# Gated cross-attention and BitNet FFN: P kept in float32 with one float32 product with V, and the second Hadamard transform's butterflies on one engine

**Trace summary.** One profiled execution on the slowest core, in us unless ns is written; L12 is line 12 of the kernel. 1 busy time (PEld: TensorE's weight loads), 2 busy tenths in 40 slices (PEclk: granted clock), 3 DMA queues, 4 the chain that ended last, 5 costly groups with the idle time before them and its releaser, 6 DMA issues.

```text
span 3130.2 us, 65429 instructions
## 1 busy us (share of the span) xinstructions
PE 2569.0 (82%) x21830; PEld 1369.2 (44%) x21830; DVE 2241.2 (72%) x3795; ACT 1767.9 (56%) x2525; POOL 1738.3 (56%) x998
## 2 busy tenths in 40 slices
PE   4778888888888988888888888988888888888874
PEld 0344444444444444444444444444444444444442
DVE  6677777777777677777776777776777777677754
ACT  2656566556555555556555555555555556555661
POOL 0456566555556555556555656555656555656562
PEclk9789898898889899888988888898888889888887
DMA  5421121122112122111122111122112122111110
GB/s 171 113 62 41 36 48 41 42 52 52 32 42 50 34 52 53 32 46 43 37 53 52 33 45 48 33 52 53 32 46 48 32 52 52 33 45 48 25 25 7
DMA packets 132451, 147.85 MB, mean 47 GB/s; under 512 B 16624, under 2 KB 115696, under 8 KB 130800
## 3 DMA queue, kind: packets, MB, share of 16 engines
q1 hardware_dynamic: 132080, 143.06, 18.0%
HBM read 33.69 MB, written 8.39 MB: 13 GB/s over the span
## 4 chain that ended last, share of the span: by engine, by line
PE 39%; issue 33%; DVE 16%; POOL 8%; ACT 3%; POOLq 0%; DVEq 0%; DMA 0%; SPq 0%; ACTq 0%
PE psS L944 4%; PE psA L922 4%; PE psS L945 4%; PE psC L1091 4%; DVE neg_max L619 3%; POOL hb L506 3%; DVE hb L725 3%; POOL P_hl L517 2%; PE psO L965 2%; PE psA L874 2%; PE psC L1061 2%; PE psO L967 2%; PE psO L966 2%; PE psA L875 2%; PE psA L876 2%
## 5 line engine op out<-in xcount | busy, mean ns | idle before, releaser
L517 POOL TENSOR_TENSOR P_hl<-P,P_hl 128x1024 f16<-128x1024 f32 x512 | 1130.1, 2208 | 1127.5 <-ACT P_hl L829 1087.5
L819 ACT ACTIVATE P<-psS,shift 128x512 f32<-128x512 f32 x1024 | 705.0, 689 | 711.9 <-PE psS L945 702.0
L619 DVE TENSOR_REDUCE neg_max<-psA 128x1 f16<-128x512 f32 x1024 | 684.4, 685 | 90.0 <-PE psA L922 74.4
L922 PE MATMUL psA<-qk 64*128 64x512 f16 x1024 | 398.3, 425 | 284.2 <-DVE neg_max L619 181.5
L829 ACT CAST P_hl<-P 128x1024 f16<-128x1024 f32 x512 | 535.4, 1046 | 43.1 <-ACT P L819 5.5
L965 PE MATMUL psO<-v_hi,P_hl 128*128 128x65 f16 x4096 | 540.2, 206 | 0.0
L967 PE MATMUL psO<-v_hi,P_hl 128*128 128x65 f16 x4096 | 533.8, 204 | 0.0
L966 PE MATMUL psO<-v_lo,P_hl 128*128 128x64 f16 x4096 | 533.7, 203 | 0.0
L965 PEld LDWEIGHTS psO<-v_hi,P_hl 128*128 128x128 f16 x4096 | 416.9, 105 | 153.7 <-issue 58.6
L944 PE MATMUL psS<-q,k 128*128 128x512 f16 x1024 | 440.9, 431 | 51.9 <-issue 50.4
L966 PEld LDWEIGHTS psO<-v_lo,P_hl 128*128 128x128 f16 x4096 | 416.8, 106 | 119.0 <-issue 47.6
(11 more groups left out here) (149 smaller groups left out, 4049.4 us busy)
## 6 DMA issues: line engine op xcount, KB each, us to landing
k<-qk SPq DMA_DIRECT2D x384, 128.0 KB, 2.4
q<-qk SPq DMA_DIRECT2D x384, 128.0 KB, 2.4
xt<-in_x SPq DMA_DIRECT2D x32, 256.0 KB, 2.7
ct<-in_ctx SPq DMA_DIRECT2D x32, 256.0 KB, 2.8
out_y<-z SPq DMA_DIRECT2D x32, 256.0 KB, 2.0
hb<-in_w_gateT SPq DMA_DIRECT2D x4, 1024.0 KB, 6.4
hb<-in_w_upT SPq DMA_DIRECT2D x3, 1024.0 KB, 4.8
hb<-in_w_downT SPq DMA_DIRECT2D x3, 1024.0 KB, 5.0
```

Source lines behind the costliest of these rows:

```text
L517: G.tensor_tensor(P_hl[:, h % 2, 1, part, :], P[:, c % 2, :].rearrange("p (t i) -> p t i", t=2), P_hl[:, h % 2, 0, part, :], ALU.subtract) ...
L619: V.tensor_reduce(neg_max[:, h, it:it + 1], psA[:, u % A_BANKS, :], AX.X, ALU.max, negate=True).then_inc(a_free, 1)
L819: S.activation(P[:, c % 2, (jt % 2) * N:(jt % 2 + 1) * N], psS[:, u % S_BANKS, :], ACT.Exp, bias=shift[:]).then_inc(p_done, 1)
L922: mm(out, qk[rows, 0, h // 2, 128 * it:128 * it + 128], qk[rows, 2, h // 2, :], start=True, stop=True).then_inc(a_filled, 1)
```

**Starting point.**

| | before |
|---|---|
| time, median of 3 runs | 3133.9 us (3129.24 to 3138.55) |
| span of the profiled execution | 3130.2 us |
| TensorE busy (matmul) | 2569.0 us (82%) |
| VectorE busy | 2241.2 us (72%) |
| ScalarE busy | 1767.9 us (56%) |
| GpSimd busy | 1738.3 us (56%) |
| matmuls P x V (L965 to L967), 3 x 4096 | 203 to 206 ns each, pipelined |
| GpSimd low part of P (L517), 512 | 1130.1 us |
| ScalarE high part of P (L829), 512 | 535.4 us |
| butterflies, VectorE L725 / GpSimd L506, 128 each | 303.2 / 368.0 us |

**Reference program.**

```python
q = einsum('oc,bcn->bon', Wq, layernorm(x));  k, v = split(einsum('oc,bcm->bom', Wkv, ctx))
attn = softmax(einsum('bhdi,bhdj->bhij', q, k), axis=-1)        # per head 512 x 512
out = einsum('bhij,bhdj->bhid', attn, v)                        # no scale on q k
x = x + tanh(g_xattn) * (Wout @ out + bout)
h = layernorm(x)
gate, up = h_bitlinear(h, w_gate), h_bitlinear(h, w_up)         # 512 -> 2048
x = x + tanh(g_ffn) * h_bitlinear(silu(gate) * up, w_down)      # 2048 -> 512
# h_bitlinear(x, w) = act_quant(fwht(x)) @ ternary(w).T, fwht normalized over the last axis
```

**Patch.** P is kept in float32 for two whole heads, V (with its column of ones) too. Each of the four query tiles of a key tile now has one float32 matmul in place of three float16 ones, and the first of a head opens the PSUM bank. The rounding of P on ScalarE, its low part on GpSimd and the low part of V on VectorE are gone; ScalarE's copy alone frees V's bank. GpSimd makes both halves of all four butterfly stages of the second Hadamard transform.

```diff
-        zeros = sb("zeros", [1, NT * (D + 1)], F16)
-        v_hi = sb("v_hi", [128, 2, NT, H, D + 1], F16)
-        v_lo = sb("v_lo", [128, 2, NT, H, D], F16)
+        v32 = sb("v32", [128, 2, NT, H, D + 1], F32)
-        P = sb("P", [128, 2, 2 * N], F32)
-        P_hl = sb("P_hl", [128, 2, 2, NT, N], F16)
+        P = sb("P", [128, 2, NT, N], F32)
...
             def c_fly(n, par, s):
                 butterfly_waits(pool, n, s)
                 a, o = butterfly(s)
+                G.tensor_tensor(o[:, :, 0, :], a[:, :, 0, :], a[:, :, 1, :], ALU.add).then_inc(fly_p, 1)
                 G.tensor_tensor(o[:, :, 1, :], a[:, :, 0, :], a[:, :, 1, :], ALU.subtract).then_inc(fly_p, 1)
-            def b_p(n, par, hj):
...
-                G.tensor_tensor(P_hl[:, h % 2, 1, part, :], P[:, c % 2, :].rearrange("p (t i) -> p t i", t=2),
-                                P_hl[:, h % 2, 0, part, :], ALU.subtract).then_inc(p_lo, 1)
...
             def a_proj(n, par, tile):
+                if tile[0] == "v":
+                    return
...
-            def c_fly(n, par, s):
-                butterfly_waits(dve, n, s)
-                a, o = butterfly(s)
-                V.tensor_tensor(o[:, :, 0, :], a[:, :, 0, :], a[:, :, 1, :], ALU.add).then_inc(fly_v, 1)
...
+                if name == "v":
+                    S.copy(v32[:, par, i, :, 0:D],
+                           psA[:, u % A_BANKS, :].rearrange("p (h d) -> p h d", h=H)).then_inc(v_free, 1)
+                    return
...
-                S.activation(P[:, c % 2, (jt % 2) * N:(jt % 2 + 1) * N], psS[:, u % S_BANKS, :], ACT.Exp,
+                    p_read(act, n, h, jt + 1)
+                S.activation(P[:, h % 2, jt, :], psS[:, u % S_BANKS, :], ACT.Exp,
                              bias=shift[:]).then_inc(p_done, 1)
-            def b_p(n, par, hj):
...
-                    S.copy(P_hl[:, h % 2, 0, jt - 1:jt + 1, :],
-                           P[:, c % 2, :].rearrange("p (t i) -> p t i", t=2)).then_inc(p_hi, 1)
...
-                if jt == 0:
-                    mm(psO[:, use % 2, 0:NT * (D + 1)], zeros[:, 0:128], zeros[:], start=True, stop=False)
                 for it in range(NT):
                     out = psO[:, use % 2, it * (D + 1):(it + 1) * (D + 1)]
-                    hi, lo = (P_hl[:, h % 2, half, jt, 128 * it:128 * it + 128] for half in range(2))
-                    mm(out, hi, v_hi[:, par, jt, h, :], start=False, stop=False)
-                    mm(out[:, 0:D], hi, v_lo[:, par, jt, h, :], start=False, stop=False)
-                    last = mm(out, lo, v_hi[:, par, jt, h, :], start=False,
-                              stop=jt == NT - 1 and it == NT - 1)
+                    last = mm(out, P[:, h % 2, jt, 128 * it:128 * it + 128], v32[:, par, jt, h, :],
+                              start=jt == 0 and it == 0, stop=jt == NT - 1 and it == NT - 1, skip_group_check=True)
```

More of the change, by code:

```diff
@@ L143, in gated_cross_attention_and_bitlinear_ffn @@
         a_free = sem("a_free")
+        v_free = sem("v_free")
         heads_in, max_in = [sem("heads_in_0"), sem("heads_in_1")], [sem("max_in_0"), sem("max_in_1")]
@@ L147, in gated_cross_attention_and_bitlinear_ffn @@
         p_done = sem("p_done")
-        p_hi, p_lo = sem("p_hi"), sem("p_lo")
         p_used = sem("p_used")
@@ L163, in gated_cross_attention_and_bitlinear_ffn @@
         th_done = sem("th_done")
-        fly_v, fly_p = sem("fly_v"), sem("fly_p")
+        fly_p = sem("fly_p")
         f2_max = sem("f2_max")
@@ L234, in a_use, with a_free_count, at_freed @@
             return A_ORDER.index((name, i))
+        A_FREES = sum(name != "v" for name, _ in A_ORDER)
+        def a_free_count(u):
+            own = A_ORDER[u][0] == "v"
+            count = sum((name == "v") == own for name, _ in A_ORDER[:u + 1])
+            return (v_free, NT, count) if own else (a_free, A_FREES, count)
+        def at_freed(eng, n, u):
+            s, per, count = a_free_count(u)
+            at(eng, s, per, n, count)
         LAST_PROJECTION = max(u for u, (name, _) in enumerate(A_ORDER) if name in "qkv")
@@ L275, in gated_cross_attention_and_bitlinear_ffn @@
         PLAN[17].append((1, "a_heads", 0))
-        for k in range(TICKS):
-            PLAN[k].append((0, "b_p", (k // NT, k % NT)))
         for k, name in ((28, "a_stat"), (29, "a_rstd"), (30, "a_norm"), (31, "a_lo")):
@@ L336, in butterfly_waits @@
             else:
-                at(eng, fly_v, FLY, n, s)
-                at(eng, fly_p, FLY, n, s)
+                at(eng, fly_p, 2 * FLY, n, 2 * s)
         def p_read(eng, n, h, jt):
@@ L359, in projected @@
         def projected(u):
-            return sum(name in "qkv" for name, _ in A_ORDER[:u + 1])
+            return sum(name in "qk" for name, _ in A_ORDER[:u + 1])
         def halves_of(tile, par):
             name, i = tile
-            if name == "v":
-                return v_hi[:, par, i, :, 0:D], v_lo[:, par, i, :, :]
             part = 0 if name == "q" else 2
             return qk[:, part, i, :], qk[:, part + 1, i, :]
-        def shaped_as(dst, bank):
-            return bank if len(dst.shape) == 2 else bank.rearrange("p (h d) -> p h d", h=H)
         block = cm.enter_context(nc.Block())
-        attn_raw = P[:, :, :].rearrange("p a b -> p (a b)")
+        attn_raw = P[:, 0, :, :].rearrange("p a b -> p (a b)")
         raw = [hb[:, 0, :], hb[:, 1, :], hT[:, :, :].rearrange("p a f -> p (a f)").bitcast(F32)]
@@ L421, in a_heads @@
             def a_heads(n, par, g):
-                at(sp, a_free, A_USES, n, a_use("k", 2 * g + 1) + 1)
+                at_freed(sp, n, a_use("k", 2 * g + 1))
                 sp.sem_inc(passed, 1)
@@ L435, in a_maxrow @@
             def a_maxrow(n, par, g):
-                at(sp, a_free, A_USES, n, a_use("row", g) + 1)
+                at_freed(sp, n, a_use("row", g))
                 sp.sem_inc(passed, 1)
@@ L505, in c_fly @@
                 a, o = butterfly(s)
+                G.tensor_tensor(o[:, :, 0, :], a[:, :, 0, :], a[:, :, 1, :], ALU.add).then_inc(fly_p, 1)
                 G.tensor_tensor(o[:, :, 1, :], a[:, :, 0, :], a[:, :, 1, :], ALU.subtract).then_inc(fly_p, 1)
-            def b_p(n, par, hj):
[L509 to L516, removed]
-                G.tensor_tensor(P_hl[:, h % 2, 1, part, :], P[:, c % 2, :].rearrange("p (t i) -> p t i", t=2),
-                                P_hl[:, h % 2, 0, part, :], ALU.subtract).then_inc(p_lo, 1)
             pool.wait_ge(tb_done, 1)
-            run(pool, dict(b_p=b_p, a_rstd=a_rstd_, a_lo=a_lo_, b_xb=b_xb, c_rstd=c_rstd_, c_z=c_z, c_fly=c_fly),
-                plan=delayed(("b_p",)))
+            run(pool, dict(a_rstd=a_rstd_, a_lo=a_lo_, b_xb=b_xb, c_rstd=c_rstd_, c_z=c_z, c_fly=c_fly))
         @block.vector
@@ L528, in _ @@
             V.memset(ones32[:], 1.0).then_inc(ones_done, 1)
-            V.memset(zeros[:], 0.0).then_inc(ones_done, 1)
             V.memset(shift[:], EXP_SHIFT).then_inc(ones_done, 1)
@@ L532, in _ @@
             V.memset(k2[D:D + 1, :, :], 1.0).then_inc(ones_done, 1)
-            V.memset(v_hi[:, :, :, :, D:D + 1].rearrange("p a t h o -> p (a t h) o"), 1.0).then_inc(ones_done, 1)
+            V.memset(v32[:, :, :, :, D:D + 1].rearrange("p a t h o -> p (a t h) o"), 1.0).then_inc(ones_done, 1)
             dve.wait_ge(consts_in, 16 * 5)
@@ L606, in a_proj @@
             def a_proj(n, par, tile):
+                if tile[0] == "v":
+                    return
                 u = A_ORDER.index(tile)
-                at(dve, a_split_hi, 3 * NT, n, projected(u))
+                at(dve, a_split_hi, 2 * NT, n, projected(u))
                 hi, lo = halves_of(tile, par)
-                V.tensor_tensor(lo, shaped_as(lo, psA[:, u % A_BANKS, :]), hi, ALU.subtract).then_inc(a_free, 1)
+                V.tensor_tensor(lo, psA[:, u % A_BANKS, :], hi, ALU.subtract).then_inc(a_free, 1)
             def a_max(n, par, i):
@@ L769, in _ @@
             run(dve, dict(w_scale=w_scale, w_round=w_round, w_ready=w_finish, a_stat=a_stat_, a_norm=a_norm, a_proj=a_proj, a_max=a_max, a_maxrow=a_maxrow, b_pv=b_pv, b_oT=b_oT,
-                          b_out=b_out, c_stat=c_stat_, c_norm=c_norm, c_zT=c_zT, c_had=c_had, c_xqT=c_xqT, c_gate=c_gate, c_up=c_up, c_fly=c_fly,
+                          b_out=b_out, c_stat=c_stat_, c_norm=c_norm, c_zT=c_zT, c_had=c_had, c_xqT=c_xqT, c_gate=c_gate, c_up=c_up,
                           c_hT=c_hT, c_had2=c_had2, c_hq=c_hq, c_hqT=c_hqT, c_down=c_down),
@@ L780, in _ @@
             S.activation(tg[:], gates[:], ACT.Tanh).then_inc(tanh_done, 1)
-            act.wait_ge(ones_done, 7)
+            act.wait_ge(ones_done, 6)
             def w_abs(i):
@@ L807, in a_proj @@
                     at(act, o_filled, O_USES, n, o_use("pv", H - 1) + 1 - 2 * O_USES)
+                if name == "v":
+                    S.copy(v32[:, par, i, :, 0:D],
+                           psA[:, u % A_BANKS, :].rearrange("p (h d) -> p h d", h=H)).then_inc(v_free, 1)
+                    return
```

(37 more changed lines are left out.)

**Estimate beforehand.** TensorE was taken to bound the kernel, busy 2569 us of 3130. 3130 + 610 (added work) - 450 (idle and clock given back) + 80 (butterfly wait) = about 3370 us, between 3190 and 3600.

**Effect.** Change in run time: +10.1%.

| | before | after |
|---|---|---|
| time, median of the timed runs | 3134.3 us (3129.2 to 3138.6) | 3451.2 us (3442.6 to 3454.7) |
| ratio after / before | | 1.101, interval 1.099 to 1.103 |
| span of the profiled execution | 3130.2 us | 3448.8 us |

The kernel became 10% slower. The page after, with the lines that answer to the earlier trace rows: busy time of the engines, then groups (busy us, mean ns of one, idle time ahead and what ended it).

The account below looks back on a forecast made before the run.

Parts of the forecast that it names:

- Two halves of 0.125 us, 1.0 us a key tile, 610 us more work: TensorE's float32 products with V: two 0.125 us halves each, 1.0 us a key tile, about 610 us more work net.
- VectorE's relief and the clock give back 450 us: TensorE's 561 us idle: VectorE's relief and the fuller queue return some 350 us, the clock some 100 more.
- TensorE waits some 3 us an item for the butterflies, 70 to 100 us: Before the transposes, TensorE waits some 3 us an item for GpSimd's eight butterfly halves, 70 to 100 us.
- loads and columns overlap, so a key tile takes 0.57 us: TensorE's float32 halves cost only their 65 columns, about 0.07 us; kernel at about 3010 us; chance of faster 0.17.
- the clock give 100 us back: TensorE's granted clock, where it had dropped, recovers and returns some 100 us.

**Why the prediction came out right, and which of its terms were wrong.**

The forecast was slower, 3370 us within 3190 to 3600; measured were 3451 us. Direction and range held. That the sum came within 81 us is luck: it held two large errors that leaned against each other, 234 us too much work and 371 us too little for a wait.

The runs are told here in three terms of TensorE: its work (busy time, counted as at full clock), its idle time, and what it loses while its granted clock is 0.50 (1.2 GHz, "half clock"). A key tile is one of the 1024 steps of the product with V.

**Main cause.** The float32 product with V is the larger part of the loss. Put in alone, with the butterflies shared as before, it took 3382.6 us (ratio 1.081, 1.078 to 1.084), with 368 us more work, 267 less idle time and 133 more lost to the clock; the butterflies alone on GpSimd took 3276.6 us (1.046); both together 3451.2 us against 3134.3. The whole change gives TensorE, which bounds the kernel, 376 us more work (2605 us in place of 2229, counted at full clock), while it has 84 us less idle time and loses 26 us more to its clock. The relief of the other three engines (424 us on VectorE, 498 on ScalarE, 896 on GpSimd) could only have come back through those two terms. It didn't: the wait for GpSimd's butterflies holds the idle time up, and each wait is followed by some 10 us of work at half clock (median 9.8 us; 3.3 with 128 columns in each float32 matmul in place of 65). Without that wait, with two of the four butterfly stages left out, the same product took 2999.9 us, less than before: the product is a loss here only together with the waits, for GpSimd or for VectorE's butterflies, and the half clock behind them.

**"Two halves of 0.125 us, 1.0 us a key tile, 610 us more work": too high.** The forecast took the float32 transposes for a model. The two loads and two matmuls per product were read rightly, but a half starts every 0.105 us at full clock, 0.84 us a key tile, where twelve float16 matmuls took 0.36. From first start to the next step's a key tile takes 0.934 us in place of 0.459 (medians). By starts that is 0.475 x 1024 = 486 us more, less 54 us for 256 zeroing matmuls of 0.21 us: 432 us; by busy time, at full clock, 376 us. The pace doesn't follow the columns: with 33 of them in place of 65 eight loads took the same 1.08 us, which fits a pace set by the weight load. The Trainium skill, "TensorE: Matmul & The Clock Gate", section "LDWEIGHTS (loading the stationary operand)", puts a load at its number of columns over 1.2 ns, which makes 107 ns for 128, an estimate; the halves' 105 ns at full clock agree, and at half clock they start 199 ns apart here. The same page of the Trainium skill, section "Weight-path perf modes — Fast Weight Load (FWL) and DoubleRow", leaves FP32 out of the fast load; that fits float16 pairs that start 0.03 us apart here and float32 pairs 0.105.

**"VectorE's relief and the clock give back 450 us": right for a kernel without the wait.** With two of the four butterfly stages left out, so that TensorE didn't wait, idle time was 357 us below that of before and the clock's loss 141 us: 498 us. The kernel took 2999.9 us, 4% less than before.

**"TensorE waits some 3 us an item for the butterflies, 70 to 100 us": the step that failed most.** GpSimd's eight butterfly halves took 18.9 us, as forecast. The five ticks (steps of the plan) in which they were to hide were put at 3.1 us each, the average of an item. TensorE came through them in 10.3 us (1581.9 to 1592.3), since nothing held it: VectorE had no butterflies there and the clock was full. It waited 8.5 us, 287 us in all, and then worked some ten microseconds at half clock. Against the run with two stages, wait and clock cost 451 us (273 of idle time, 167 of clock, 11 of work), not 80. The sum with measured terms is 3130 + 376 - 498 + 451 = 3459 us, 11 us above the profiled span, since the 11 us of work are in it twice; it closes by construction, and what it tells is the split.

**The rival "loads and columns overlap, so a key tile takes 0.57 us" failed on its price.** That they overlap fits the rows: with 33, 65 and 128 columns the halves started 0.100, 0.104 and 0.111 us apart at full clock, 0.80 to 0.89 us a key tile. But then the longer of the two is the load, which the rival had left out of the price.

**What the forecast didn't have: the clock depends on the product's width.** With the loads' pace all but unchanged and the waits for GpSimd at 278 to 291 us, 33, 65 and 128 columns gave 1278, 1007 and 393 us at half clock, and 3558 (one run), 3451 and 3260 us. With shared butterflies 128 columns took 3133.8 us, the time before (ratio 1.000, 0.999 to 1.001), where 65 took 3382.6. So what the product costs alone, 248 us, is all recovered at the wider product: 368 us less are lost to the clock, against 81 us more work and 54 more idle time. The prediction had the clock give 100 us back; it took 26.

What remains open: whether 65 columns alone, with no wait ahead, would ever lower the clock. The run with two stages had 466 us at half clock, the least with 65 columns, and still had other waits. How the chip decides wasn't measured, and neither was more than 128 columns.

**What to carry to other kernels.**

- Before work is moved to an idle engine in one long row, compare the row with the time that the bounding engine will need up to the reader once its own delays are gone, not with the average tick: 18.9 us didn't fit into 10.3.
- A float32 product on TensorE with a 128 x 128 stationary tile cost two halves of 0.10 to 0.11 us at full clock with 33, 65 or 128 columns. If its columns are few, try a wider one; here 63 unread columns brought 191 us, and 249 us with the butterflies shared.
- Price a wait of TensorE together with the slow stretch behind it: here 273 us of idle time came with 167 us lost to the clock.

**What the runs showed that was not expected.**

- Fewer columns made the kernel slower: 33 in place of 65 cost 107 us (one run), with the same waits and 35 us less work.
- Mean granted clocks for 33, 65 and 128 columns were 0.820, 0.854 and 0.939 with the butterflies on GpSimd, and 0.850 and 0.960 for 65 and 128 with them shared.
- The loss to a wait isn't in proportion to it: 2.58 us for VectorE ahead of 65-column products were followed by 13.8 us at a mean clock of 0.51. In all, sharing the butterflies won only 69 us of the 451 that the wait for GpSimd cost.
- GpSimd's butterfly half on 128 x 1024 float32 took 2.34 us when it made both halves. With VectorE on the other half it took 2.87 us on average before, but 2.40 with the float32 product, so company alone doesn't slow it. Before, 61 of its 128 halves took 2.3 to 2.4 us, beside 2.8 to 3.1 on VectorE, and the other 67 took 3.3 to 3.4, beside 2.5 or 1.2 on VectorE; with the float32 product only 7 did. What decides which way a pair goes wasn't looked into.
